# A graph layer with two gather phases: 103 of its edge steps move from row-by-row fetches back to GpSimd's indirect gathers, and the gather ring grows from 16 to 24 slots

**Trace summary.** How to read it: one execution, slowest core, us unless ns; L and a number is a source line. 1 busy time by engine, 2 the same in 40 slices (tenths; PEclk the granted TensorE clock), 3 DMA queues, 4 the chain that set the end, 5 groups by cost and what they waited for, 6 DMA issues and landing times.

```text
span 3903.3 us, 78059 instructions
## 1 busy us (share of the span) xinstructions
PE 3323.4 (85%) x15531; PEld 1708.6 (44%) x15531; DVE 3000.6 (77%) x6733; ACT 1433.1 (37%) x4020; POOL 2901.1 (74%) x3075
## 2 busy tenths in 40 slices
PE   3366674499999999997668999999999999999956
PEld 3254442244444444543433444444444444444424
DVE  6578876588888888887557788888888888888855
ACT  5345553333333333333453333333333333333321
POOL 7777776677777777777767777777777777777776
PEclk8565665699999999999788999999999999999977
DMA  7465333344444444343543444444444444444356
GB/s 207 127 167 145 118 120 104 116 127 120 119 123 124 115 113 126 113 124 115 139 114 115 129 122 126 129 126 129 126 131 123 129 125 125 130 120 134 114 154 195
DMA packets 295498, 503.29 MB, mean 129 GB/s; under 512 B 70564, under 2 KB 212644, under 8 KB 270180
## 3 DMA queue, kind: packets, MB, share of 16 engines
q1 hardware_dynamic: 184068, 294.22, 22.5%
q0 software_dynamic: 97888, 200.72, 21.3%
q10 hardware_dynamic: 13056, 3.37, 0.7%
HBM read 260.17 MB, written 237.86 MB: 128 GB/s over the span
## 4 chain that ended last, share of the span: by engine, by line
ACTq 26%; DMA 14%; PE 14%; issue 10%; POOL 7%; DVE 5%; ACT 5%; DVEq 4%; SPq 3%; POOLq 0%
ACTq L735 19%; DMA G<-h_tab,SRC 9%; ACTq L750 7%; POOL G L640 5%; DMA G<-feat_tab,SRC 4%; DVEq L977 4%; POOL U L640 3%; SPq L558 2%; DVE S L983 2%; ACT pT L776 2%; PE pM L1258 2%; ACT pM L776 2%; PE pM L1259 2%; PE pM L1260 2%; PE pR L1258 1%
## 5 line engine op out<-in xcount | busy, mean ns | idle before, releaser
L640 POOL DMA_INDIRECT G<-h_tab,SRC x1411 | 1331.5, 944 | 445.6 <-issue 289.9
L640 POOL DMA_INDIRECT G<-feat_tab,SRC x1364 | 1290.6, 946 | 448.3 <-issue 268.6
L776 ACT ACTIVATE pM<-G,EW 128x128 f32<-128x128 f32 x1440 | 532.6, 371 | 1093.7 <-issue 766.4
L1061 DVE TENSOR_SCALAR CP<-pH,kcode 128x1024 bf16<-128x1024 bf16 x1225 | 912.9, 745 | 3.1 <-PE pM L1260 0.4
L776 ACT ACTIVATE pT<-G,EW 128x128 f32<-128x128 f32 x1335 | 491.9, 370 | 896.5 <-issue 601.8
L1061 DVE TENSOR_SCALAR U<-pR,kcode 128x1024 bf16<-128x1024 bf16 x735 | 547.9, 745 | 6.6 <-PE pR L1260 3.1
L1258 PE MATMUL pC<-CP,A 128*128 128x512 bf16 x1274 | 483.8, 380 | 10.3 <-DVE CP L1061 9.9
L1232 PE MATMUL pH<-CP 128*128 128x98 bf16 x1563 | 298.8, 359 | 221.3 <-DVE CP L999 221.3
L1259 PE MATMUL pC<-CP,A 128*128 128x512 bf16 x1274 | 483.6, 380 | 0.0
L1258 PE MATMUL pM<-CP,A 128*128 128x512 bf16 x1176 | 446.4, 380 | 9.5 <-DVE CP L1061 9.4
L1259 PE MATMUL pM<-CP,A 128*128 128x512 bf16 x1176 | 446.5, 380 | 0.0
(11 more groups left out here) (203 smaller groups left out, 4122.9 us busy)
## 6 DMA issues: line engine op xcount, KB each, us to landing
scan<-S SPq DMA_DIRECT2D x97, 1032.0 KB
scan<-S SPq DMA_DIRECT2D x97, 1024.0 KB
GP<-feat_tab SPq DMA_DIRECT2D x3328, 0.5 KB
GA<-h_tab ACTq DMA_DIRECT2D x3328, 0.5 KB
GP<-h_tab SPq DMA_DIRECT2D x3328, 0.5 KB
GA<-feat_tab ACTq DMA_DIRECT2D x3200, 0.5 KB
G<-h_tab,SRC POOLq DMA_INDIRECT x1411
G<-feat_tab,SRC POOLq DMA_INDIRECT x1364
```

Source lines behind the costliest of these rows:

```text
L640: pool.indirect_dma_start(out=dst, out_offset=None, in_=table, in_offset=bass.IndirectOffsetOnAxis(ap=idx, axis=0)).then_inc(s, 16)
L776: act.activation(scaled(t), v, ACT.Copy, scale=EW[:, t:t + 1]).then_inc(s_mul, 1)
L1061: dve.tensor_scalar(HOT[phase][:, k % NHOT, :], sources(phase).bitcast(BF16), kcode[:, j:j + 1], None, ALU.is_equal).then_inc(s_o2, 1)
```

**Timings so far.**

| What | Value |
|---|---|
| Time, median of 3 runs | 3903.6 us (3903.3 to 3905.39) |
| Time of the profiled execution | 3905.04 us |
| Span of the profile | 3903.3 us |
| PE busy | 3323.4 us (85%) |
| DVE busy | 3000.6 us (77%) |
| ACT busy | 1433.1 us (37%) |
| POOL busy | 2901.1 us (74%) in 3,075 instructions |
| Row fetches by ScalarE's queue | 3,200 in phase 0 and 3,328 in phase 1 |
| Row fetches by SyncE's queue | 3,328 in each phase |
| Gathers from `feat` and from `h` | 1,364 and 1,411 |

**Task.**

```python
def layer(node_features, src, dst, edge_weight_raw, W_pool, b_pool, W1_self, W1_neigh, b1, W2_self, W2_neigh, b2):
    deg = segment_sum(ones_like(edge_weight_raw), dst, N)
    wsum = segment_sum(edge_weight_raw, dst, N)
    w = edge_weight_raw / maximum(wsum, EPS)[dst]
    feat = relu(node_features @ W_pool + b_pool)
    neigh = segment_max(feat[src] * w[:, None], dst, N)
    neigh = where(deg[:, None] > 0, neigh, 0.0)
    rst = node_features @ W1_self + neigh @ W1_neigh + b1
    rst = rst / maximum(norm(rst, axis=1, keepdims=True), EPS)
    h = relu(rst)
    neigh2 = segment_sum(h[src] * w[:, None], dst, N) / maximum(deg, 1.0)[:, None]
    return relu(h @ W2_self + neigh2 @ W2_neigh + b2)
x = x + layer(maximum(layernorm(x), 0.0), src, dst, edge_weight, ...)
```

**Patch.** All steps that were fetched row by row are gathered by GpSimd. Phase 0 has 51 more gathers (1,415) and phase 1 has 52 more (1,463). The 13,184 single-row DMAs, the register loads of their offsets, the offset tile `IX` with its load and its shift, and the buffers `GA` and `GP` are gone. The ring `G` has 24 slots. The picks on TensorE, the steps from `XR`, the scan and its stores are as they were.

```diff
-NG = 16
+NG = 24
...
-FETCHED = set(ROWA) | set(ROWS_SP)
-GORD = [(0, t) for t in SEQ if (0, t) not in PAT and (0, t) not in FETCHED] + \
-    [(1, t) for t in range(TS) if (1, t) not in PAT and (1, t) not in FETCHED]
+GORD = [(0, t) for t in SEQ if (0, t) not in PAT] + [(1, t) for t in range(TS) if (1, t) not in PAT]
...
-        GA = sb("GA", [P, NGS, D])
-        GP = sb("GP", [P, NGP, D])
-        IX = sb("IX", [P, P], I32)
...
-                    sp.dma_start(IX[:, :], srcr).then_inc(s_ixl, 16)
...
-                    fetch_rows(phase, b)
...
             def multiply(phase, t):
                 n = slot_of(phase, t)
-                fetch_rows(phase, t)
...
-                elif (phase, t) in AAT:
-                    k = AAT[phase, t]
-                    act.wait_ge(s_arow[k % NGS], 16 * P * (k // NGS + 1))
-                    v = GA[:, k % NGS, :]
-                elif (phase, t) in PAIR:
-                    k = PAIR[phase, t]
-                    act.wait_ge(s_prow[k % NGP], 16 * P * (k // NGP + 1))
-                    v = GP[:, k % NGP, :]
...
-            act.wait_ge(s_ix, 1)
...
-                    dve.wait_ge(s_ixl, 16)
-                    dve.tensor_scalar(IX[:, :], IX[:, :], 9, None, ALU.logical_shift_left).then_inc(s_ix, 1)
```

More of the change, by code:

```diff
@@ L136 @@
 TWO = 0x40000000
-U8 = mybir.dt.uint8
 def tiles_of(g):
@@ L178, in own_store_block, with build @@
     return (OWN_FIRST + OWN_EACH * (g + 1)) // T + 1
-def build(nc, x, src, srcq, srcr, dstx, ew, w_pool, b_pool, w1s, w1n, b1, w2s, w2n, b2, out):
+def build(nc, x, src, srcq, dstx, ew, w_pool, b_pool, w1s, w1n, b1, w2s, w2n, b2, out):
     feat = nc.dram_tensor("feat_tab", (NP, D), F32).ap()
@@ L342, in build @@
         s_sst = [sem(f"s_sst{i}") for i in range(NS)]
[L343 to L346, removed]
         s_oh = sem("s_oh")
@@ L474, in raw_arrived @@
                 eng.wait_ge(s_x[max(i for i in range(len(LOADS)) if sum(LOADS[:i]) <= g)], 16)
-        flat = [tab.rearrange("n d -> (n d)").bitcast(U8) for tab in (feat, htab)]
         block = ctx.enter_context(nc.Block())
@@ L516, in store_blocks @@
                 all_done(sp, (s_fst, s_hst)[phase], NGR)
-                if phase == 0:
-                    sp.wait_ge(s_ix, 1)
                 for b in range(NB):
@@ L543, in store_blocks @@
                 sp.dma_start(tab[:, r[LAST]:TS, :], SR[phase][:, (NB - 1) % NS, LAST:len(r), 0:w]).then_inc(s_tail, 16)
[L545 to L560, removed]
             def load_nodes(g):
@@ L1390, in _ @@
             node_stage(1, s_y)
-_NAMES = ["x", "src", "srcq", "srcr", "dstx", "ew", "w_pool", "b_pool", "w1s", "w1n", "b1", "w2s", "w2n", "b2"]
+_NAMES = ["x", "src", "srcq", "dstx", "ew", "w_pool", "b_pool", "w1s", "w1n", "b1", "w2s", "w2n", "b2"]
 def kernel(x, src, dst, edge_attr_128, edge_weight, L0_gnn_W_pool, L0_gnn_b_pool, L0_gnn_W1_self,
@@ L1412 @@
     srcq = np.stack([srcs[:, list(quad_steps(u))].T.reshape(-1) for u in range(QN)])
-    srcr = filled(np.stack([srcs[:, t] for _, t in ROWA + ROWS_SP]), 0, P, 0)
-    given = [filled(x, 0, NP, 0), srcs[:, order], srcq, srcr, dstx, filled(edge_weight, 0, EP, 0),
+    given = [filled(x, 0, NP, 0), srcs[:, order], srcq, dstx, filled(edge_weight, 0, EP, 0),
              L0_gnn_W_pool, L0_gnn_b_pool, L0_gnn_W1_self, L0_gnn_W1_neigh, L0_gnn_b1,
```

**After the run.** Change in run time: +2.5%.

The changed kernel takes 4000.94 us (median of 8 runs, 3996.24 to 4007.3) against 3903.45 us for the kernel before (8 runs, 3900.92 to 3905.39). The ratio is 1.0252, with a 95% interval from 1.0241 to 1.0264: 97.5 us slower. The profiled execution has a span of 4001.0 us.

The account below looks back on a forecast made before the run. The prediction took GpSimd's gathers, 1.246 us each, to set the pace in both edge phases. Its terms summed as 3903.6 + 65 + 64 - 30 = 4002 us; it predicted 4003 us, range 3990 to 4026 us.

Parts of the forecast that it names:

- GpSimd's gathers set the end of both phases: Both edge phases: GpSimd sets the pace, a gather coming no sooner than about 1.246 us after the last.
- Phase 1 grows by 65 us: Phase 1, already at the gather floor: 52 more gathers on GpSimd's path add 65 us.
- Phase 0 grows by 64 us and gives back about 30: Phase 0: 51 more gathers add 64 us; about 30 of the 38 us lost above the floor return.
- Eight more slots to ride out stalls: Phase 0: eight more ring slots ride out stalls, one of three reasons for about 30 us back.
- ScalarE rid of over two DMA issues a step: Phase 0: ScalarE loses over two DMA issues a step, one of three reasons for about 30 us back.
- Consumers asked for 3.5% fewer steps per unit of time: Phase 0: consumers face 3.5% fewer steps per unit of time, one of three reasons for about 30 us back.
- histograms, steps from XR and row fetches load the consumers: Phase 0, 300 to 1100 us: these loads on consumers make GpSimd wait for slots, 33 us in all.
- The strongest way to the other side: Row fetches cause part of the 0.30 us between gathers; period falls to 1.19 us, about 3890 us; faster given 0.03.

**Why the prediction was right in the time and partly wrong in the reason.**

**GpSimd's gathers set the end of both phases: right, but for some 30 us of phase 0.** A gather is 0.944 us busy with 0.30 us of idle time before it, and no gather came faster when the row fetches went. The Trainium skill, page "DMA: Bandwidth & Descriptors", section "SWDGE vs HWDGE vs iDMA", says that for DMAs of GpSimd a Q7 core computes the descriptors in software. No run here shows what fills the 944 ns; that they are the same with and without the other DMAs fits with work of GpSimd itself. Leaving the 103 steps out altogether, neither gathered nor fetched, took 129.8 us off the changed kernel with a ring of 16 on the same chip, 1.26 us for each gather, while TensorE stayed at 99% busy in the late stretch. This is the main cause of the measured outcome of +97.5 us: 103 more gathers on the engine that sets the pace, worth 128 us at 1.246 us each, of which 30 us came back in phase 0.

**Phase 1 grows by 65 us: right, measured 64.1.** The gathers from `h` span 1825.1 us instead of 1761.0 us. There the fetched rows had been free, since SyncE, at 17.0 us for a block of 16 steps against 17.9 us for GpSimd, kept up with the steps.

**Phase 0 grows by 64 us and gives back about 30: right in size, wrong in its cause.** The gathers from `feat` span 33.3 us more. The kernel before stood 38.1 us above its floor of 1.246 us a gather there, and the changed one stands 7.8 us above. The prediction gave three reasons for the return, and looked only at GpSimd's waits, which name ScalarE as the one waited for. It did not ask what ScalarE itself was waiting for.

- "Eight more slots to ride out stalls" was not a cause of this return. The changed kernel with 16 slots takes 3998.95 us, and the loss is the same 7.8 us.
- "ScalarE rid of over two DMA issues a step" was half a reason. With ScalarE's rows alone put back to gathers in phase 0, the kernel of before took 3917.21 us: 25 gathers worth 31.2 us cost 13.5 us, so that 17.7 us came back. But with SyncE's rows alone put back all of it came back, with ScalarE's issues in place. They made SyncE's backlog dearer and cost nothing without it.
- "Consumers asked for 3.5% fewer steps per unit of time" was not needed. With 10 gathers more in phase 0 instead of 51, and SyncE's fetches of phase 0 begun only behind its first 36 blocks, 32.8 us came back.
- As for what caused the waits, "histograms, steps from XR and row fetches load the consumers" had the right stretch and one right name in three. Histograms and steps from `XR` are all still there in the changed kernel, whose longest wait of a gather for ScalarE is 0.3 us. What the steps from `XR` do is to make the steps come faster than SyncE can fetch rows, which is one part of its backlog. The row fetches did harm mainly by coming late, and only in part as a load on ScalarE.

**What had held up phase 0: SyncE's queue, whose pace the prediction had not worked out.** ScalarE waited 29.4 us for rows that SyncE fetched, 13.6 us of it at one step, and GpSimd then stood 14.0 us before a full ring, 4 us of it while ScalarE issued rows of its own. VectorE waited 23.2 us for SyncE's stores of the scan. SyncE had fallen behind in two stretches. In blocks 4 to 7 of 16 steps it issued transfers for the tables of nodes beside its 36 rows, took 21 to 25 us a block, and was 14 us behind at their end. Then came the stretch in which one step in five takes its rows from `XR`: SyncE needed 17.4 us a block between 300 and 700 us, GpSimd about 15.3 us, and the backlog grew to 39 us. Two runs show that SyncE's fetches are the cause. With SyncE's 26 steps of phase 0 gathered and all else as before, the kernel took 3904.9 us, so that 26 gathers cost 1.2 us and not 32.4. With SyncE's fetches of phase 0 merely begun behind these two stretches, at block 36, so that 16 of the 26 steps stayed fetched, it ran at 0.9948 of the time of before. No run tells how much of the loss each stretch made.

**The sum held for a reason that it did not know.** It had 3903.6 + 65 + 64 - 30 = 4002 us, and 4000.94 us was measured. The size of the return came from the trace, by what was lost against the floor, and held whatever the cause, because the change took away the cause with the rest. A change of one part alone would have been priced wrongly: without ScalarE's rows only 17.7 us came back, and what a deeper ring gives beside the row fetches no run tried. Eight slots are 10 us of gathers (8 x 1.246), so by an estimate from the longest wait they could have taken at most 10 of its 14.0 us.

**The strongest way to the other side did not come.** It was that the gathers come every 1.19 us once the row fetches are gone. The period stayed at 1.25 us (1825.1 us for 1,463 gathers), as the gathers from `x` had shown. Its price of 3890 us was also off by its own figures: 0.056 us less for each of 2,878 gathers is 161 us below 4002 us, about 3841 us.

**What to carry to other kernels.**

Price a moved piece of work by the period of the engine that sets the pace, busy time and the idle time before each instruction together (here 1.246 us a gather), and check that period where the suspected disturbance is absent. When the limiting engine waits for its consumer, follow the wait one step further: here GpSimd waited for ScalarE, ScalarE for SyncE's rows, and SyncE for nothing. Work handed to a spare queue is free only where that queue keeps up with the local pace of the consumer, so compare the two stretch by stretch, with everything else that the queue issues there. The time between a block's end and its store shows the backlog, which can be older than the stall that it causes (here 14 us of 39 us). Move the share out of the stretches where the queue falls behind before giving it up.

**What the runs showed of the hardware.**

A step of 128 rows costs a queue that fetches each row by a DMA of its own far more than it costs GpSimd as one gather. One such instruction on SyncE shows 0.228 us, but runs of 36 rows took about 16 us, 0.44 us a row; what fills the rest was not tried. One step is then some 56 us of SyncE (128 x 0.44), against 1.25 us of GpSimd. The Trainium skill, page "DMA: Bandwidth & Descriptors", section "Issuing engines are not separate DMA queues", says that spreading DMAs over engines saves only the sequencer's time for issuing, "which is usually small relative to the DMA itself". In this kernel that time is what decides: in the changed kernel a gather into the ring lands in a median of 2.5 us after its issue while a new one is issued every 1.25 us, and the 103 gathers that were off GpSimd's queue had been worth 97.5 us in spite of the stalls.

The 13,184 single-row DMAs did not lengthen a gather: 944 ns in the median with them and without. Whether it landed later beside them is not shown, since the trace of the kernel before holds no landing of a gather into the ring. It cost nothing that the runs show: with them the 1,411 gathers of phase 1 span 1761.0 us, 2.9 us above 1,411 x 1.246.
